# Expert hidden layer computed transposed with weights fetched per block, one ScalarE pass moved in the edge count, and a second scatter buffer in the last two expert stages

**Profiler page.** The page is one execution under the profiler, slowest core; times in us unless marked ns, Lnnn a source line. Parts: engine busy times, 40 slices in busy tenths (PEclk is TensorE's granted clock), DMA queues, the critical chain, the costliest instruction groups (busy, mean ns, idle before and its releaser), DMA issues. The chain is left out here.

```text
span 4387.4 us, 58336 instructions
## 1 busy us (share of the span) xinstructions
PE 3090.5 (70%) x13430; PEld 2198.4 (50%) x13431; DVE 2313.9 (53%) x4716; ACT 978.8 (22%) x1806; POOL 1048.2 (24%) x825
## 2 busy tenths in 40 slices
PE   3555554426677773996599769997883896896796
PEld 2232332225555553664255547775783564595564
DVE  6778888874444445555733343333436444434543
ACT  0022333420111111221132212222341122242121
POOL 0000000028888850221000013332000453000354
PEclk9787777757788885998999779998995998896898
DMA  2222233334444437122355532222774333496233
GB/s 69 106 90 90 97 133 131 120 128 102 102 98 101 100 70 287 34 31 55 131 185 183 206 141 32 34 33 54 258 259 157 64 57 72 150 322 229 55 56 71
DMA packets 331341, 514.61 MB, mean 117 GB/s; under 512 B 55324, under 2 KB 279648, under 8 KB 322240
## 3 DMA queue, kind: packets, MB, share of 16 engines
q1 hardware_dynamic: 241600, 408.03, 26.7%
q0 software_dynamic: 89600, 104.92, 12.6%
HBM read 357.98 MB, written 160.83 MB: 118 GB/s over the span
## 5 line engine op out<-in xcount | busy, mean ns | idle before, releaser
L1300 POOL DMA_INDIRECT att_got<-feat,edges_src_i x400 | 527.5, 1319 | 136.4 <-issue 114.4
L2066 PE MATMUL blk_y<-ffn_w,blk_hidT 128*128 x2304 | 536.9, 383 | 26.4 <-DVE blk_hidT L2153 22.7
L2012 POOL DMA_INDIRECT blk_xg<-xn,gidx x200 | 196.0, 980 | 1493.2 <-SPq L1998 1415.0
L2045 PE MATMUL blk_h<-ffn_w,blk_xT 128*128 x1152 | 537.0, 602 | 0.9 <-issue 0.9
L2066 PEld LDWEIGHTS blk_y<-ffn_w,blk_hidT 128*128 128x128 f32 x2304 | 433.7, 191 | 189.0 <-issue 139.8
L2023 POOL DMA_INDIRECT xres<-blk_y,sidx x200 | 316.9, 1585 | 733.1 <-DVE blk_y L2163 318.3
L1328 PE MATMUL att_ag<-att_msg,att_hot 125*128 125x260 f32 x992 | 334.3, 495 | 167.4 <-DVE att_hot L1435 160.0
L831 DVE CUSTOM_DVE_ANT_0 cnt_junk<-cnt_a_row,cnt_gone 128x3200 bf16<-128x3200 f32 x100 | 347.7, 3483 | 10.3 <-ACT cnt_gone L772 6.2
L2138 DVE TENSOR_TENSOR blk_hid<-blk_h,blk_b 128x512 f32<-128x512 f32 x288 | 196.0, 689 | 288.1 <-PE blk_h L2045 287.9
L1328 PEld LDWEIGHTS att_ag<-att_msg,att_hot 125*128 125x128 f32 x992 | 229.4, 243 | 227.7 <-issue 179.8
L747 PE MATMUL cnt_acc<-cnt_hot_cell,cnt_hot_src 125*128 x1216 | 276.5, 381 | 52.7 <-DVE cnt_hot_cell L854 52.4
(11 more groups left out here) (353 smaller groups left out, 4436.3 us busy)
## 6 DMA issues: line engine op xcount, KB each, us to landing
agg_block<-adj SPq DMA_DIRECT2D x50, 832.0 KB, 4.4
adj<-cnt_strip SPq DMA_DIRECT2D x25, 1600.0 KB, 7.1
adjT<-cnt_counts SPq DMA_DIRECT2D x25, 1600.0 KB, 10.5
agg_block<-adj SPq DMA_DIRECT2D x50, 768.0 KB, 4.2
ffn_w<-in_L_w SPq DMA_DIRECT2D x32, 1024.0 KB, 24.0
agg_block<-adjT SPq DMA_DIRECT2D x25, 832.0 KB, 4.2
agg_feat<-feat SPq DMA_DIRECT2D x150, 128.0 KB, 4.4
agg_block<-adjT SPq DMA_DIRECT2D x25, 768.0 KB, 4.1
```

Source lines behind the costliest of these rows:

```text
L1300: e.indirect_dma_start(got[:, k, i, :], None, K.feat, bass.IndirectOffsetOnAxis(ap=K.src_i[:, t:t + 1], axis=0)).then_inc(gathered[k], 16)
L2012: e.indirect_dma_start(xg[:, b % B4, :], None, K.xn, bass.IndirectOffsetOnAxis(ap=K.gidx[:, b:b + 1], axis=0)).then_inc(gathered[b % B4], 16)
L2045: ins = e.matmul(h_ps[f][:, :], xT[:, s, h, :], w1[:, bass.ds(x_, 1), h, f * 512:(f + 1) * 512].rearrange("p a f -> p (a f)"), start=h == ...
L2066: ins = e.matmul(y_ps[s][:, 0:D], hidT[:, s, c, :], w2[:, bass.ds(x_, 1), c, :].rearrange("p a f -> p (a f)"), start=c == 0, stop=c == FC - 1)
```

**Timings so far.**

| | before |
|---|---|
| time, median of 3 runs | 4388.39 us (4386.37 to 4388.41) |
| the profiled execution's own time | 4389.16 us |
| its span | 4387.4 us |
| TensorE busy (matmul) | 3090.5 us, 70% |
| VectorE busy | 2313.9 us, 53% |
| ScalarE busy | 978.8 us, 22% |
| GpSimd busy | 1048.2 us, 24% |
| mean granted TensorE clock | 0.848 of full speed |
| memory traffic | 514.61 MB, mean 117 GB/s |

**Reference program.**

```python
for layer in range(4):
    x = x + gnn[layer](layernorm(x), src, dst)
    x = x + moe[layer](layernorm(x))

def moe(x):                                   # what the changed block loop computes
    experts, weight = route(x @ gate + gate_b)       # 1 or 2 of 8 experts for each node
    for e in experts:
        h = act(x @ W1[e] + b1[e])                   # 256 -> 1024 or 512
        y = h @ W2[e] + b2[e]                        # -> 256
        out += weight[e] * y
```

**Patch.**

- Expert blocks: W1 is the stationary operand and the turned rows the moving one, so the hidden rows come out turned (hidden feature on the partition), in pieces of 128 x 128; ScalarE adds the bias (now one number per partition) and applies the activation from PSUM into `hidT`, in 8 or 4 instructions per block. The transpositions of the hidden rows, VectorE's bias pass over them and both copies are gone; the copy of the turned inputs goes from ScalarE to VectorE. Each block's W1 and b1 (1 MB or 0.5 MB) are fetched from memory for that block into one of four buffers; W1 and b1 are no longer loaded for the whole layer.
- Layers 2 and 3: odd blocks are scattered into a second region of `xres`, with a semaphore of their own, so that two scatters can be in flight. The next stage (project_mlp after layer 2, the output stage after layer 3) loads both regions and adds them; the regions are zeroed during the count stage.
- Count stage: ScalarE makes the mask after its third window of a strip, not before the first; TensorE reads the ranges of a window just ahead of it.

```diff
 (count stage, TensorE)
-                        of = [ranges_of(e, j, i) for i in range(WPT)]
                         for i in range(WPT):
+                            of = ranges_of(e, j, i)
 (count stage, ScalarE)
                         j = g * U + k
-                        if late(j, 2):
-                            mark(*ago(g, k, 2))
                         strip_free(g, k)
                         for i in range(WPT):
...
+                            if i == 2 and late(j, 2):
+                                mark(*ago(g, k, 2))
 (count stage, SyncE)
+                for i in (1, 2):
+                    e.dma_start(tiles_of(K.xres[i * ROWS_X:i * ROWS_X + NP, :]), blank[:].broadcast_to([P, T, D])).then_inc(blanked, 16)
 (project_mlp)
+                    e.dma_start(more[:, of, :], tiles_of(K.xres[ROWS_X:ROWS_X + NP, :])[:, of, :]).then_inc(x_in[g], 16)
...
+            @block.gpsimd
+            def _(e):
+                for g in range(G):
+                    of = slice(g * U, (g + 1) * U)
+                    e.wait_ge(x_in[g], 32)
+                    e.tensor_tensor(x[:, of, :], x[:, of, :], more[:, of, :], ALU.add).then_inc(x_full[g], 1)
 (experts, SyncE: the weights of each block)
+                    def body(g):
+                        of = experts_of(e, g)
+                        for s in range(B4):
+                            b = g * B4 + s
+                            if late(b, B4):
+                                e.wait_ge(h_act, FC * (b - B4 + 1))
+                                e.sem_inc(passed, 1)
+                            e.dma_start(w1[:, s, :], inp[f"L{layer}_w1b"][bass.ds(of[s], 1), :, :].rearrange("a p f -> p (a f)")).then_inc(w1_in[s], 16)
 (experts, GpSimd; WAYS is 2 in layers 2 and 3, else 1)
-                        if b > 0:
-                            e.wait_ge(scattered, 16 * b)
+                        if b >= WAYS:
+                            e.wait_ge(scattered[b % WAYS], 16 * (b // WAYS))
 (experts, TensorE)
-                        for f in range(FB):
+                        for c in range(FC):
                             for h in range(H):
-                                ins = e.matmul(h_ps[f][:, :], xT[:, s, h, :], w1[:, bass.ds(x_, 1), h, f * 512:(f + 1) * 512].rearrange("p a f -> p (a f)"),
+                                ins = e.matmul(h_ps[s][c // 4][:, (c % 4) * 128:(c % 4 + 1) * 128], w1[:, s4, h * F + c * 128:h * F + (c + 1) * 128], xT[:, s, h, :],
                                                start=h == 0, stop=h == H - 1)
-                    def turn_h(b, s):
-                        for f in range(FB):
...
-                                ins = e.transpose(hT_ps[f][:, i * 128:(i + 1) * 128], hid[:, s, (4 * f + i) * 128:(4 * f + i + 1) * 128], K.ident[:])
 (experts, ScalarE)
+                            for c in range(FC):
+                                if c % 4 == 0:
+                                    e.wait_ge(h_sum, FB * b + c // 4 + 1)
+                                e.activation(hidT[:, s, c, :], h_ps[s][c // 4][:, (c % 4) * 128:(c % 4 + 1) * 128], func,
+                                             bias=w1[:, s4, H * F + c:H * F + c + 1]).then_inc(h_act, 1)
 (finish)
-                e.dma_start(K.out.rearrange("n d -> (n d)").rearrange("(a b) -> a b", a=P), K.xres[0:N, :].rearrange("n d -> (n d)").rearrange("(a b) -> a b", a=P)).then_inc(written, 16)
+                for g in range(G):
+                    of = slice(g * C, (g + 1) * C)
+                    e.dma_start(x[:, of], flat(K.xres[0:N, :])[:, of]).then_inc(x_in[g], 16)
+                    e.dma_start(more[:, of], flat(K.xres[2 * ROWS_X:2 * ROWS_X + N, :])[:, of]).then_inc(x_in[g], 16)
+                for g in range(G):
+                    of = slice(g * C, (g + 1) * C)
+                    e.wait_ge(full, g + 1)
+                    e.dma_start(flat(K.out)[:, of], x[:, of]).then_inc(written, 16)
```

More of the change, by code:

```diff
@@ L25 @@
 SLOTS = 128
+ROWS_X = NP + SLOTS
 EXACT = 4095.0
@@ L99, in __init__ @@
         self.adjT = dram("adjT", [NP, NP])
-        self.xres = dram("xres", [NP + SLOTS, D])
+        self.xres = dram("xres", [3 * ROWS_X, D])
         self.xn = dram("xn", [NP, D])
@@ L191, in settle, with node_stats @@
         self.eng.wait_ge(self.sem, self.n)
-def node_stats(e, link, x, st, mean, rstd, sq, diff, power, x_in=None):
+def node_stats(e, link, x, st, mean, rstd, sq, diff, power, x_in=None, each=16):
     for t in range(T):
         if x_in is not None and t % U == 0:
-            e.wait_ge(x_in[t // U], 16)
+            e.wait_ge(x_in[t // U], each)
         link(e.bn_stats(st[:, t, :], x[:, t, :]))
@@ L642, in count_edges @@
         far = ph.sb("far", [P, 1])
+        blank = ph.sb("blank", [P, 1, D])
+        blank_made, blanked = ph.sem("blank_made"), ph.sem("blanked")
         top = ph.sb("top", [P, HEADS, T])
@@ L684, in _ @@
                 approx = dict(allow_small_or_imprecise_dtypes=True)
+                e.memset(blank[:], 0.0).then_inc(blank_made, 1)
                 e.iota(lanes[:], pattern=[[1, P]], base=0, channel_multiplier=0, **approx).then_inc(numbered, 1)
@@ L712, in _ @@
                     e.wait_ge(laid[k], 16 * G)
+                e.wait_ge(blanked, 32)
             @block.tensor
@@ L749, in unit @@
                                 ins.then_inc(used, 1)
-                            units_of(e, of[i], earlier, unit)
-                            earlier = earlier + of[i][1]
+                            units_of(e, of, earlier, unit)
+                            earlier = earlier + of[1]
                             e.matmul(acc[i % 2][1][:, 0:2], zero[:, 0:P], zero[:, 0:2], start=False, stop=True, skip_group_check=True).then_inc(counted, 1)
@@ L1520, in project_mlp @@
         y = ph.sb("y", [P, T, D])
+        more = ph.sb("more", [P, T, D])
         xT = ph.sb("xT", [128, H, NP])
@@ L1535, in project_mlp @@
         x_in = [ph.sem(f"x_in{g}") for g in range(G)]
+        x_full = [ph.sem(f"x_full{g}") for g in range(G)]
         w_in, stored = ph.sem("w_in"), ph.sem("stored")
@@ L1936, in _ @@
                 do(e.tensor_scalar(free[:], used, K.dump[:, 1:2], K.dump[:, 0:1], ALU.mult, ALU.add))
+                if layer >= 2:
+                    odd = free[:].rearrange("p (b i) -> p b i", i=2)[:, :, 1]
+                    do(e.tensor_scalar(odd, odd, float((layer - 1) * ROWS_X), None, ALU.add))
                 do(e.tensor_tensor(K.sidx[:, 0:NB], free[:], tok, ALU.add))
@@ L1956, in experts @@
         weights_in = outer.sem("weights_in")
-        bnames = {0: "L0_ffn_b", 1: "L1_ffn_b", 2: "L2_ffn_b", 3: "L3_ffn_b"}[layer]
         def w_load(e):
             for x_ in range(E):
-                e.dma_start(w1[:, x_, :, :], inp[f"L{layer}_w1"][:, x_, :, :]).then_inc(weights_in, 16)
                 e.dma_start(w2[:, x_, :, :], inp[f"L{layer}_w2"][:, x_, :, :]).then_inc(weights_in, 16)
-            e.dma_start(b2[:].rearrange("p e d -> p (e d)"), bcast(inp[bnames + "2"].rearrange("e d -> (e d)"), 128)).then_inc(weights_in, 16)
-        WIN = 16 * (2 * E + 1)
+            e.dma_start(b2[:].rearrange("p e d -> p (e d)"), bcast(inp[f"L{layer}_ffn_b2"].rearrange("e d -> (e d)"), 128)).then_inc(weights_in, 16)
+        WIN = 16 * (E + 1)
         route(K, layer, choices, w_load)
         with Phase(nc, f"blk{layer}") as ph:
-            b1 = ph.sb("b1", [128, E, F])
+            w1 = ph.sb("w1", [128, B4, H * F + FC])
             xg = ph.sb("xg", [128, B4, D])
             xT = ph.sb("xT", [128, 2, H, 128])
-            hid = ph.sb("hid", [128, 2, F])
             hidT = ph.sb("hidT", [128, 2, FC, 128])
@@ L1976, in experts @@
             xT_ps = ph.ps("xT_ps")
-            h_ps = [ph.ps(f"h{i}") for i in range(FB)]
-            hT_ps = [ph.ps(f"hT{i}") for i in range(FB)]
+            h_ps = [[ph.ps(f"h{i}{f}") for f in range(FB)] for i in range(2)]
             y_ps = [ph.ps(f"y{i}") for i in range(2)]
             gathered = [ph.sem(f"gathered{i}") for i in range(B4)]
[L1981 to L1984, removed]
+            w1_in = [ph.sem(f"w1_in{i}") for i in range(B4)]
+            WAYS = 2 if layer >= 2 else 1
+            scattered = [ph.sem(f"scattered{i}") for i in range(WAYS)]
+            tick, turned, xT_made, passed = (ph.sem(n) for n in ("tick", "turned", "xT_made", "passed"))
+            h_sum, h_act, y_sum, y_biased, y_made, guard = (
+                ph.sem(n) for n in ("h_sum", "h_act", "y_sum", "y_biased", "y_made", "guard"))
             def late(v, n=1):
@@ L1995, in experts_of @@
                 word = e.value_load(K.eblk[0:1, bass.ds(g, 1)], min_val=0, max_val=8 ** (B4 + 1) - 1)
-                return [((word >> (3 * i)) & 7).with_bounds(min_val=0, max_val=E - 1) for i in range(B4 + 1)]
+                return [((word >> (3 * i)) & 7).with_bounds(min_val=0, max_val=E - 1) for i in range(B4)]
             with nc.Block() as block:
@@ L2001, in _ @@
                 def _(e):
```

(123 more changed lines are left out.)

7 lines of the change are left out of this document (4 added, 3 removed).

**Predicted.** The prediction took TensorE to bound layers 0 and 1, serial scatters layers 2 and 3, and VectorE the count stage. 60 + 78 + 60 + 20 - 25 = 193 us off gave 4195 us, 8 times in 10 between 4130 and 4265.

**Outcome.** New time over old: 0.9558, so faster.

| | before | after |
|---|---|---|
| time, median of 4 runs | 4387.38 us | 4191.1 us (4189.2 to 4194.74) |
| ratio | | 0.9558 (95% interval 0.9544 to 0.9573) |
| span of the profiled execution | 4387.4 us | 4193.0 us |
| TensorE busy | 3090.5 us | 2996.3 us |
| VectorE busy | 2313.9 us | 2071.6 us |

What follows compares the result with a forecast made beforehand.

Steps and rivals of the forecast that it cites:

- The three places: Block loops of layers 0 and 1 (60 us off), of layers 2 and 3 (78 us), and the count stage (about 60 us).
- Layers 0 and 1: about 60 us forecast: Block loop bound by TensorE: without turning hidden rows a block takes 7.2 to 7.4 us, about 0.7 less, times 88 blocks.
- The worry: Expansion in the expert blocks: 128-column products need four times the weight loads, which might not hide behind the stream.
- The estimate of 0.11 to 0.12 us a record: Expansion in the expert blocks: each 128-column product at that pace, 3.5 to 3.8 us for 32 against 3.60.
- the 1.04 us: Layer 1's block loop: TensorE's time per 7.98 us block in turning the hidden rows, which the change removes.
- Layers 2 and 3: 78 us forecast: Block loop bound by serial scatters at 4.58 us a block: two in flight and no turning save 0.7 us times 112 blocks.
- the 3.9 forecast: Layers 2 and 3: TensorE sets the pace at about 3.9 us a block with two scatters in flight and no turning.
- might take some back: Layers 2 and 3: weight traffic, 0.5 MB a block, shares the DMA engines with gathers and scatters; no size given.
- Edge count: 60 us forecast: Count stage, bound by VectorE, idle 80 us for TensorE's products: making the mask later frees about 60 us.
- Starts and additions: 20 off, 25 on: Layer starts about 20 us shorter from less weight loading; project_mlp's load and add about 11 us more, output stage about 14.
- The case for slower: Expert blocks: 128-column products at weight-load plus stream, about 0.21 us a record, giving about 4540 us; slower had chance 0.05.

**Why the prediction was right.**

The forecast was 4195 us in a range of 4130 to 4265; measured were 4191.1 us. The three places that it named were the right ones, but two of its terms were mis-sized, layers 0 and 1 by 26 us too little and layers 2 and 3 by 24 us too much. That the total came within 4 us is luck.

**Main cause.** Three stages got shorter, and each share was shown by undoing its part alone. The hidden rows come out of TensorE already turned: with the old expert blocks put back, two scatter buffers kept, the kernel took 4318.8 us, 128 us more. Two scatters in flight in layers 2 and 3: with serial scatters it took 4271.5 us, 80 us more. The mask made later in the edge count: with it back at the start of a strip, 4243.2 us, 52 us more. These add up to 260 us, not 196: the first two act on each other in layers 2 and 3, which counts about 50 us twice (worked out over 110 steps from the periods in the table below), and 22 us go back on the added loads and additions.

**Layers 0 and 1: about 60 us forecast over 88 blocks, 0.7 us each.** Layer 1 did just that, 7.93 to 7.20 us a block, 40 us over its 55 steps. The worry was the weight loads: the product with 128 moving columns needs four times as many. The estimate of 0.11 to 0.12 us a record held: a whole run of 32 of them in layer 0 took

```profile
1802.12 3.74 PE L2079 MATMUL blk_h<-blk_xT,blk_w 128*128 128x128 f32 x32
```

3.74 us (with the last one's tail of 0.28 us taken off, 3.46 us for the 31 before it, 0.112 us each), against 3.60 for the old eight. So the loads stay hidden behind the stream at 128 float32 columns, although one load is recorded at a mean of 0.195 us. The Trainium skill ("TensorE: Matmul & The Clock Gate", LDWEIGHTS (loading the stationary operand)) gives the load as columns / 1.2 in ns, so an estimate of 107 ns for 128 columns. The pace of 0.112 us agrees with it, the recorded length of one load does not. The Trainium skill ("TensorE: Matmul & The Clock Gate", Step-by-step: what each phase is for) also has the next tile's weights loading while this tile's product runs; 0.112 us a record agrees with that, and not with one after the other.

Layer 0 was the first mis-sized term. It fell by 1.49 us a block, not 0.7: 46 us over 31 steps, and with layer 1's 40 some 86 instead of 60. The prediction counted it like layer 1, from whose trace it took the 1.04 us. In the kernel before, VectorE in layer 0 also replaces not-a-number and infinite values (the guard), and the chain for this stood ahead of the copy of the turned hidden rows. The timeline of layer 0 before the change:

```profile
1904.38 0.45 DVE L2175 COPY_PREDICATED blk_y<-blk_bad,blk_fill 128x256 f32<-128x256 int32 x1 [0.15 <-DVE blk_bad L2171]
1904.98 1.04 DVE L2175 COPY_PREDICATED blk_y<-blk_bad,blk_fill 128x256 f32<-128x256 int32 x2 [0.15 <-DVE blk_y L2175]
...
1907.07 0.69 DVE L2153 COPY blk_hidT<-blk_hT 128x512 f32<-128x512 f32 x1 [1.05 <-issue]
...
1908.10 3.71 PE L2066 MATMUL blk_y<-ffn_w,blk_hidT 128*128 x16 [1.38 <-DVE blk_hidT L2153]
```

TensorE waited 1.38 us for a copy that stood behind the guard (for the 1.05 us just ahead of the copy the trace names no releaser). With the guard taken out of the old kernel, layer 0 fell from 8.64 to 7.89 us a block, as layer 1. The new loop has no such copy, as ScalarE writes the hidden rows straight from PSUM; so in layer 0, where the guard itself stayed, the change saved the 0.7 us of turning and 0.75 us of waiting.

**Layers 2 and 3: 78 us forecast, 0.7 us a block to a pace of 3.9; about 54 us came, 4.13 and 4.16.** This is the second mis-sized term. The mechanism, serial scatters, was right. TensorE's own pace is 3.70 us, better than the 3.9 forecast, but the weight traffic, mentioned as something that might take some back and given no price, kept the loop 0.35 to 0.45 us a block from it. How the parts combine, us a block in layer 2:

| | serial scatters | two in flight |
|---|---|---|
| hidden rows turned, weights resident | 4.65 (before) | 4.34 |
| hidden rows not turned, W1 fetched per block | 4.91 | 4.13 (after) |
| the same without W1's traffic | | 3.79 |
| the same with traffic, gathers a block earlier | | 3.70 |

The transposed form with its weight traffic, without the second buffer, makes these layers slower than before (4.91): it relieves TensorE, which did not bound, and the turn of the serial scatters, which did, got longer (that the traffic lengthened it is argued, not shown by a run of its own). Only with two in flight does the lighter TensorE shorten the block, to 4.13 from 4.34. What was left over TensorE's 3.7 us was the gathers' landing, 2.8 us before and 4.3 to 4.6 after. The timeline of the changed kernel in layer 2:

```profile
3403.82 0.35 DVE L2157 TENSOR_SCALAR blk_y<-blk_y,wslot 128x256 f32<-128x256 f32 x1
...
3405.03 1.59 POOL L2054 DMA_INDIRECT xres<-blk_y,sidx  x1 [1.28 <-DVE blk_y L2157]
...
3406.92 0.98 POOL L2043 DMA_INDIRECT blk_xg<-xn,gidx  x1 [0.30 <-issue]
...
3407.63 0.43 PE L2067 MATMUL blk_xT_ps<-ident,blk_xg 128*128 128x128 f32 x2 [0.41 <-DMA blk_xg<-xn,gidx]
```

A finished block releases its scatter, behind it on GpSimd stands the next gather, and TensorE needs those rows two turns later: a round over about three blocks, longer by the 1.5 us that the gather lost, by this estimate 0.5 us a block; measured were 0.35 to 0.45. With W1's traffic taken away the kernel took 4153.4 us; with the traffic left and the gathers issued a block earlier, 4145.7 us, TensorE busy without a gap at a DMA share of 0.87. So the bandwidth was there, only the order did not allow for the latency. By the Trainium skill ("DMA: Bandwidth & Descriptors", Queues, rings and completion order) a DMA engine serves its queues in turn, a packet at a time, so a gather's packets stand between those of the weights; the longer landing agrees, though the turns themselves are not seen in any run, and where the gather is issued ahead of the weights, as in layer 1, it landed after 2.8 us beside the traffic too (last section).

**Edge count: 60 us forecast, 64.5 came.** The step was right: ScalarE, waiting for the mask's buffer before its first window, left TensorE's accumulators full, and VectorE behind them idle. ScalarE's wait for that buffer fell from 341.0 to 19.2 us and VectorE's for TensorE from 81.6 to 4.1 us (140 to 890 us). With the mask alone put back at its old place they were 340.9 and 73.6 us again, and 52 us of the time came back. The other 7 us of the stage were not isolated.

**Starts and additions: 20 off, 25 on.** From the first gather to the first scatter the four layers gained 5.5, 7.0, 2.7 and 0.8 us, 16 in all; with the old blocks put back all of it was lost. In layer 1 the first gathers landed after 9.8 to 10.9 us before the change and 6.5 to 6.6 after it, which fits the load of b1 that is gone ahead of them. What lies outside the edge count, the block loops, project_mlp and the output, the routing included, took 4.5 us more in all, so less weight traffic during routing gained no time there. The extra load and add in project_mlp cost 7.2 us (11 forecast) and the output stage 14.7 (14 forecast).

**The case for slower**, 128-column products at 0.21 us a record, did not come: 0.112. Its price was also added up wrongly: it lets the rest give back 115 us, where the forecast's own terms beside the block loops make 60 + 20 - 25 = 55, so that case would have been about 4600 us and not 4540.

**What to carry to other kernels.**

Changing which operand stands still can give a product's result already turned; with 128 moving float32 columns this cost 4% more time in the product (3.74 us for 3.60) and saved the turning, a bias pass and two copies. Before crediting a lighter engine, ask what bounds that loop: here the lighter TensorE, with its weight traffic, was a loss where serial scatters bound, and a gain beside a second buffer. When a change adds bulk traffic, look for small transfers with latency in a round and issue them a turn earlier; one moved instruction was worth 45 us here.

**What was not expected of the hardware.**

- Beside 0.5 MB of weights a block a small gather landed after 4.3 to 4.6 us (medians) in layers 2 and 3 instead of 2.8, at a DMA share of 0.79. It is not the amount alone: with 1 MB for each 7.2 us the median was 2.8 us in layer 1 and 4.7 us in layer 0, and with serial scatters and 0.5 MB a block it was 3.1 and 2.9 us. What goes with it in the traces is the order of issue. The gather (POOL) and the fetch of W1 (SPq), first in layer 1, then in layer 0:

```profile
2703.51 0.98 POOL L2043 DMA_INDIRECT blk_xg<-xn,gidx  x1 [0.30 <-issue]
2704.72 0.34 SPq L2032 DMA_DIRECT2D blk_w<-in_L_w1b  x1
...
1800.18 14.84 SPq L2032 DMA_DIRECT2D blk_w<-in_L_w1b  x3
1801.66 0.98 POOL L2043 DMA_INDIRECT blk_xg<-xn,gidx  x1 [0.30 <-issue]
```

  In the stretches looked at the gather was issued 1.2 to 1.3 us ahead of the fetch in layer 1, 1.4 to 1.5 us behind it in layer 0, mostly within 0.8 us of it in layers 2 and 3, and mostly 1.7 to 2.1 us ahead of it with serial scatters. No run moved the fetch alone, so this is not shown as the cause. In layers 0 and 1 TensorE did not wait for the gathers.
- At a DMA share of 0.87 and 212 GB/s nothing on TensorE waited any more, once the gathers were early.
- The granted clock was 1.00 in the block loops after the change, with gaps on TensorE (121.1 of 130 us busy in layer 2) and without them (140 of 140 in layer 0, where before the change it was 224.6 of 240 at a clock of 0.99). In the edge count, where TensorE's busy time rose from 390 to 433 of 740 us, it went from 0.78 to 0.83.
